# Last passes of 27 tiles, 34 slots for the backward gathers, and backward tiles summed four at a time over eight PSUM banks

### What is the reference?

```python
def _typed_pass(feat, W, bias, src_idx, dst_idx, etypes, norm_per_edge, n):
    proj = jnp.einsum('ni,rio->rno', feat, W)
    m = proj[etypes, src_idx] + bias
    m = m * norm_per_edge[:, None]
    return segment_sum(m, dst_idx, num_segments=n)

m_forward = _typed_pass(feat, Wf, forward_bias, src, dst, etypes, norm_f, n)
m_backward = _typed_pass(feat, Wb, backward_bias, dst, src, etypes, norm_b, n)
return s + s + self_bias + m_forward + m_backward      # s = feat @ loop_weight
```

### Which lines change?

Both last passes run 27 tiles instead of 34 (`ENDING`), and their last matmul and last addition count for the tiles left out. Backward, the second half of a pass has 17 slots of its own, in the staging buffer and in the weights' memory, and semaphores of its own, so that 34 gathers can be outstanding. Backward, TensorE waits for four tiles at once, then runs their four matmuls one after the other, and goes over all eight banks of PSUM instead of four. The last forward pass projects a bank after each tile instead of after every four, and its one-hot matrices for the next pass come after the projection.

```diff
+    ENDING = (E + NB * PADS) // P - (PASSES - 1) * TILES
+    assert HALF < ENDING <= TILES
...
+        IN_STAGE = R * D // (D + 1)
+        late_rows = stage[:, :, :].rearrange("p a f -> p (a f)")[:, 0:IN_STAGE * (D + 1)].rearrange("p (s c) -> p s c", c=D + 1)
+        last_rows = w_mem[:, KC * H + HC * D:KC * H + HC * D + (HALF - IN_STAGE) * (D + 1)].rearrange("p (s c) -> p s c", c=D + 1)
...
+        gathered_late = [sem(f"gathered_late{n}") for n in range(HALF)]
+        def slot_rows(backward, half, s):
+            if not (backward and half == 1):
+                return grow, s
+            return (late_rows, s) if s < IN_STAGE else (last_rows, s - IN_STAGE)
...
+            def gather(table, i, backward, first=False, tiles=TILES):
+                for half in range(2):
+                    for t in range(min(HALF, tiles - half * HALF)):
+                        at = TILES * i + half * HALF + t
+                        if not backward or (first and half == 0):
+                            pool.wait_ge(S["mm_done"], at + 1)
+                        elif not first:
+                            pool.wait_ge(S["mm_done"], at + 1 - HALF)
+                        if t == 0:
+                            pool.wait_ge(S["half_ready"], 2 * i + half + 1)
+                        pool.sem_inc(S["gather_go"], 1)
+                        rows, s = slot_rows(backward, half, t)
+                        done = gathered_late[t] if backward and half == 1 else gathered[t]
+                        g.indirect_dma_start(rows[:, s, 0:D], None, table,
+                                             bass.IndirectOffsetOnAxis(rows_i[:, half, t:t + 1], 0)).then_inc(done, 16)
             pool.wait_ge(S["pool_const"], 11)
             for a in range(2):
                 pool.wait_ge(stored[a], NB * 16)
-            with pool.Fori(0, PASSES) as i:
-                gather(table_f, i)
+            with pool.Fori(0, PASSES - 1) as i:
+                gather(table_f, i, False)
+            gather(table_f, PASSES - 1, False, tiles=ENDING)
             for a in range(2):
                 pool.wait_ge(stored[a], 2 * NB * 16)
-            with pool.Fori(PASSES, 2 * PASSES) as i:
-                gather(table_b, i)
+            g.memset(late_rows[:, :, D:D + 1], 1.0).then_inc(S["pool_const"], 1)
+            g.memset(last_rows[:, :, D:D + 1], 1.0).then_inc(S["pool_const"], 1)
+            gather(table_b, PASSES, True, True)
+            with pool.Fori(PASSES + 1, 2 * PASSES - 1) as i:
+                gather(table_b, i, True)
+            gather(table_b, 2 * PASSES - 1, True, tiles=ENDING)
             pool.wait_ge(S["mm_done"], 2 * PASSES * TILES + HALF)
...
-                    if i is not None and k == 4:
+                    if i is not None and k == 4 and following is not None:
                         one_hots(i + 1, 0)
+                if i is not None and following is None:
+                    one_hots(i + 1, 0)
                 if i is not None:
                     one_hots(i + 1, 1)
                     skip_runtime_bounds_check_because="the block is masked to six bits and clamped to the last one")
                 return blocks
-            def add_tile(i, t, blk):
+            def add_tile(i, t, blk, count=1, banks=ring):
                 dve.wait_ge(S["mm_done"], TILES * i + t + HALF + 1)
                 dve.wait_ge(S["added"], TILES * i + t + 4)
                 to = acc[:, bass.ds(blk, 1), :].rearrange("p a c -> p (a c)")
-                v.tensor_tensor(to, ring[t % 4][:, 0:D + 1], to, ALU.add).then_inc(S["added"], 1)
+                v.tensor_tensor(to, banks[t % len(banks)][:, 0:D + 1], to, ALU.add).then_inc(S["added"], count)
             def self_loop(i, at):
...
                 dve.wait_ge(S["h_ready"], 2 * i + 2)
                 v.tensor_tensor(hb, hb, bias_bc[:, 2, :], ALU.add).then_inc(S["h_ready"], 1)
-            def add_tiles(i, between=None, at=None):
+            def add_tiles(i, between=None, at=None, tiles=TILES, banks=ring):
                 for half in range(2):
                     blocks = load_blocks(i, half)
-                    for s in range(HALF):
+                    for s in range(min(HALF, tiles - half * HALF)):
                         t = half * HALF + s
-                        add_tile(i, t, blocks[s])
+                        add_tile(i, t, blocks[s], TILES - t if t == tiles - 1 else 1, banks)
                         if between is not None:
                             between(t)
                         if t == SELF_AT and at is not None:
...
-            with dve.Fori(SPLIT + 2, PASSES) as i:
+            with dve.Fori(SPLIT + 2, PASSES - 1) as i:
                 add_tiles(i, None, i)
+            add_tiles(PASSES - 1, None, PASSES - 1, ENDING)
             def fold_scales(d):
...
-            with dve.Fori(PASSES, 2 * PASSES) as i:
+            def add_backward(i, tiles):
                 def bias_on_the_way(t):
                     if t == SELF_AT:
                         fold_bias(0, i - PASSES).then_inc(S["h_ready"], 1)
-                add_tiles(i, bias_on_the_way)
+                add_tiles(i, bias_on_the_way, tiles=tiles, banks=bank)
+            with dve.Fori(PASSES, 2 * PASSES - 1) as i:
+                add_backward(i, TILES)
+            add_backward(2 * PASSES - 1, ENDING)
             dve.wait_ge(S["h_ready"], 3 * NB + 1)
...
+            def backward_pass(i, tiles):
+                for first in range(0, tiles, BURST):
+                    group = range(first, min(first + BURST, tiles))
+                    pe.wait_ge(S["onehots_ready"], 2 * i + group[-1] // HALF + 1)
+                    pe.wait_ge(S["added"], TILES * i + (4 if first == 0 else max(4, group[-1] - len(bank) + 5)))
+                    for t in group:
+                        half, s = t // HALF, t % HALF
+                        if half == 0:
+                            pe.wait_ge(gathered[s], 16 * i + 16 * PASSES + (16 if s < ENDING - HALF else 0))
+                        else:
+                            pe.wait_ge(gathered_late[s], 16 * i - 16 * PASSES + 16)
+                    for t in group:
+                        half, s = t // HALF, t % HALF
+                        rows, at = slot_rows(True, half, s)
+                        te.matmul(bank[t % len(bank)][:, 0:D + 1], onehot[:, half, s, :], rows[:, at, :],
+                                  start=True, stop=True).then_inc(S["mm_done"], TILES - t if t == tiles - 1 else 1)
             pe.wait_ge(S["wb_in"], KC * 16)
             pe.wait_ge(S["loop_in"], KC * 16)
-            def forward_pass(i, odd, turn_next):
+            def forward_pass(i, odd, turn_next, between=4, tiles=TILES):
                 n = i + NB
                 pe.wait_ge(S["xt_ready"], n + 2)
...
                     if k == TURN_AT and turn_next:
                         turn_block(n + 1, 1 - odd)
                     project_bank(n, k, odd)
-                    for t in range(2 + 4 * k, 2 + 4 * k + 4):
+                    for t in range(2 + between * k, 2 + between * (k + 1)):
                         sum_tile(i, t)
+                for t in range(2 + between * PB, tiles):
+                    sum_tile(i, t, count=TILES - t if t == tiles - 1 else 1)
             with pe.Fori(0, SPLIT // 2) as j:
                 for a in range(2):
...
             with pe.Fori(SPLIT // 2, (NB - 1) // 2) as j:
                 for a in range(2):
                     forward_pass(2 * j + a, (a + NB) % 2, True)
-            forward_pass(NB - 1, (2 * NB - 1) % 2, False)
-            with pe.Fori(PASSES, 2 * PASSES) as i:
-                for t in range(TILES):
-                    sum_tile(i, t)
+            forward_pass(NB - 1, (2 * NB - 1) % 2, False, 1, ENDING)
+            pe.wait_ge(S["pool_const"], 13)
+            pe.wait_ge(S["proj_out"], 2 * NB * PB + 2)
+            pe.wait_ge(S["h_ready"], 2 * NB + 1)
+            with pe.Fori(PASSES, 2 * PASSES - 1) as i:
+                backward_pass(i, TILES)
+            backward_pass(2 * PASSES - 1, ENDING)
             def router(i, odd):
                 pe.wait_ge(S["xt2_ready"], i + 2)
```

More of the change, by code:

```diff
@@ L79, in gnn_ffn_kernel @@
     ROW_SHARE = 10
+    BURST = 4
     MERGE_SHARE = 11
@@ L354, in _ @@
             g.memset(grow[:, :, D:D + 1], 1.0).then_inc(S["pool_const"], 1)
-            def gather(table, i):
-                for t in range(TILES):
[L359 to L368, removed]
+            def gather(table, i, backward, first=False, tiles=TILES):
[13 more added lines that the diff above has]
+                                             bass.IndirectOffsetOnAxis(rows_i[:, half, t:t + 1], 0)).then_inc(done, 16)
             pool.wait_ge(S["pool_const"], 11)
@@ L373, in _ @@
                 pool.wait_ge(stored[a], NB * 16)
-            with pool.Fori(0, PASSES) as i:
-                gather(table_f, i)
+            with pool.Fori(0, PASSES - 1) as i:
+                gather(table_f, i, False)
+            gather(table_f, PASSES - 1, False, tiles=ENDING)
```

(16 more changed lines are left out.)

### What does the profiler show before the change?

How to read it: one execution, slowest core, us unless ns; L and a number is a source line. 1 busy time by engine, 2 the same in 40 slices (tenths; PEclk the granted TensorE clock), 3 DMA queues, 4 the chain that set the end, 5 groups by cost and what they waited for, 6 DMA issues and landing times.

```text
span 5398.4 us, 70215 instructions
## 1 busy us (share of the span) xinstructions
PE 4622.7 (86%) x11956; PEld 2310.9 (43%) x11956; DVE 2959.8 (55%) x7628; ACT 2123.5 (39%) x4933; POOL 3200.2 (59%) x3350
## 2 busy tenths in 40 slices
PE   8999978777777778778876888889999898987899
PEld 4444444444444444445443333333333333333666
DVE  8999747666666666677434333333333333333552
ACT  3444445444444444435443333333333333332721
POOL 0000047777777777777776777777777777776000
PEclk9999989999999999999997555555555555555899
DMA  6333344444444454444545333333333333335000
GB/s 204 148 149 154 148 167 156 149 148 157 150 150 152 155 163 158 155 154 155 188 151 117 105 105 105 105 105 105 105 105 105 105 105 105 105 105 88 0 28 20
DMA packets 223500, 679.12 MB, mean 126 GB/s; under 512 B 59750, under 2 KB 91044, under 8 KB 198299
## 3 DMA queue, kind: packets, MB, share of 16 engines
q0 software_dynamic: 159936, 436.95, 28.9%
q1 hardware_dynamic: 63450, 241.12, 11.5%
HBM read 463.02 MB, written 214.80 MB: 126 GB/s over the span
## 4 chain that ended last, share of the span: by engine, by line
PE 39%; POOL 24%; DMA 18%; issue 11%; DVE 5%; POOLq 1%; DVEq 1%; ACT 1%; SPq 0%; ACTq 0%
POOL g_mem L367 24%; PE bank L1152 17%; PE bank L1205 15%; DMA g_mem<-table_f,rows_i 12%; DMA g_mem<-table_b,rows_i 5%; PE bank L1290 3%; PE bank L1277 3%; DVE acc_mem L917 2%; POOLq L361 1%; DVEq L907 1%; PE bank L1144 1%; DVE h_mem L730 1%; DVE h_mem L724 1%; POOLq L366 0%; DMA w_mem<-in_wf 0%
## 5 line engine op out<-in xcount | busy, mean ns | idle before, releaser
L1205 PE MATMUL bank<-g_mem,oh_mem 128*128 128x257 f32 x6664 | 2822.9, 532 | 690.1 <-DMA g_mem<-table_f,rows_i 333.6
L917 DVE TENSOR_TENSOR acc_mem<-bank,acc_mem 128x257 f32 x3332 | 1417.1, 425 | 2067.3 <-PE bank L1205 1794.7
L1205 PEld LDWEIGHTS bank<-g_mem,oh_mem 128*128 128x128 f32 x6664 | 1363.7, 243 | 2261.5 <-DVE acc_mem L917 1475.7
L367 POOL DMA_INDIRECT g_mem<-table_f,rows_i x1666 | 1621.3, 973 | 1141.3 <-issue 904.8
L367 POOL DMA_INDIRECT g_mem<-table_b,rows_i x1666 | 1576.5, 946 | 533.0 <-issue 458.3
L418 ACT ACTIVATE oh_mem<-iota_f,loc_f 128x128 f32<-128x128 f32 x3332 | 993.8, 387 | 1591.8 <-DVE loc_f L891 1587.0
L1152 PE MATMUL bank<-w_mem,xts 128*128 128x512 f32 x3136 | 1463.3, 607 | 11.7 <-DMA w_mem<-in_wf 6.0
L435 ACT ACTIVATE stage<-bank 128x512 f32<-128x512 f32 x784 | 461.4, 594 | 1321.3 <-PE bank L1152 1308.8
L1152 PEld LDWEIGHTS bank<-w_mem,xts 128*128 128x128 f32 x3136 | 603.2, 195 | 581.3 <-issue 545.9
L421 ACT ACTIVATE oh_mem<-oh_mem 128x2176 f32<-128x2176 f32 x196 | 395.4, 2017 | 6.2
L730 DVE TENSOR_TENSOR h_mem<-h_mem 128x256 f32<-128x256 f32 x904 | 321.4, 419 | 0.0
(11 more groups left out here) (175 smaller groups left out, 1207.3 us busy)
## 6 DMA issues: line engine op xcount, KB each, us to landing
table_f<-stage SPq DMA_DIRECT2D x98, 1024.0 KB, 3.8
table_b<-stage SPq DMA_DIRECT2D x98, 1024.0 KB, 4.4
g_mem<-table_f,rows_i POOLq DMA_INDIRECT x1666
g_mem<-table_b,rows_i POOLq DMA_INDIRECT x1666
out<-h_mem SPq DMA_DIRECT2D x48, 128.0 KB, 1.7
w_mem<-in_wf SPq DMA_DIRECT2D x4, 1024.0 KB, 12.6
w_mem<-in_wb SPq DMA_DIRECT2D x2, 2048.0 KB, 13.9
h_mem<-in_x SPq DMA_DIRECT2D x2, 1536.0 KB
```

Source lines behind the costliest of these rows:

```text
L367: g.indirect_dma_start(grow[:, s, 0:D], None, table, bass.IndirectOffsetOnAxis(rows_i[:, half, s:s + 1], 0)).then_inc(gathered[s], 16)
L917: v.tensor_tensor(to, ring[t % 4][:, 0:D + 1], to, ALU.add).then_inc(S["added"], 1)
L1205: te.matmul(ring[t % 4][:, 0:D + 1], onehot[:, half, s, :], grow[:, s, :], start=True, stop=True).then_inc(S["mm_done"], 1)
```

### How fast was the old version?

| | |
|---|---|
| time, median of 3 | 5399.85 us (5399.47 to 5402.18) |
| the profiled execution's own time | 5400.1 us |
| its span | 5398.4 us |
| TensorE busy | 86% of the span |
| GpSimd busy | 59% |
| VectorE busy | 55% |
| ScalarE busy | 39% |
| forward sums, 1300 to 2600 us: granted clock, DMA share | 0.97, 0.49 |
| backward sums, 2900 to 4860 us: granted clock, DMA share | 0.57, 0.36 |

### What happened to the run time?

Run time went down by 0.5%.

The changed kernel takes 5374.43 us (median of 5 runs, 5372.87 to 5375.77) against 5399.85 us before (5399.47 to 5402.18). That is 25.4 us less; the ratio is 0.995 with a 95% interval of 0.9939 to 0.9962.

A forecast was written before the change was run, and what follows sets the result against it. The prediction took GpSimd's gather every 1.25 us to set the pace where the change acts, with gains only at the stream ends: 5399.9 - 9 (backward end) - 20 (middle) = 5371 us, between 5358 and 5382.

The forecast's parts named there:

- the end of the backward stream: End of the backward gathers: seven fewer padding gathers save 11.6 us, the last burst gives 2.4 us back, net 9 us.
- the middle: Between forward and backward streams: store wait mostly goes, 5.82 us wait goes, a wait for indices replaces them; 20 us gain.
- No gain per backward tile: Backward passes: GpSimd's gather every 1.25 us sets the pace; slots, banks and bursts of four can't shorten it.
- seven padding tiles at 1.65 us of transfer each: End of the backward stream: the pile stays but sits seven tiles lower, 11.6 us less.
- a last burst of three tiles: End of the backward stream: three tiles start only when all have landed, 1.19 us each, giving 2.4 us back.
- Padding tiles pile up because all their descriptors read one row: Padding gathers: 128 descriptors read one row, so a tile costs about 1.65 us of transfer, not 1.25.
- folding would end 12 to 15 us earlier: Middle, on VectorE: folding ends 12 to 15 us before 2911 us, so the second backward pass starts near 2910, not 2930.
- The strongest way to the other side: Backward passes: burst waits add 0.1 us per tile, TensorE limits at 1.29 us, about 5437 us; chance of slower 0.09.

### Why was the prediction right?

The prediction was 5371 us (5358 to 5382), by 9 us at the end of the backward stream and 20 us in the middle, between the forward and the backward stream; measured are 5374.43 us, 25.4 us less than before. The mechanism was right, with one step in the middle that missed by 5 to 6 us. The main cause of the gain is the seven padding tiles that each of the two gather streams leaves out. With the short last passes alone the kernel took 5380.82 us against 5402.31 on the same chip (ratio 0.9962, where the whole change has 0.995), and with everything but the short last passes 5399.4 us (0.9997, no difference).

**No gain per backward tile: right.** The prediction held that GpSimd's gather every 1.25 us sets the pace and that slots, banks and bursts can't shorten it. Between 2960 and 4900 us both kernels issue 1552 gathers. With TensorE waiting for one tile at a time instead of four, the time was 5373.21 us (ratio 0.9946 against 0.995), the same within the intervals. The gather's own row shows 0.95 us of GpSimd however late the data comes, in one case 18.01 us later. The Trainium skill, Perfetto Trace Analysis, section "DMA Instruction — SWDGE (GPSIMD)", says that the profiler's end of such an instruction is the end of descriptor generation and not of the data movement. The trace agrees: 0.95 us in the row, 2.7 to 18 us until the data has landed.

**The end of the backward stream: 9 us forecast, 9.5 measured, partly by luck.** The forecast took 11.6 us from seven padding tiles at 1.65 us of transfer each, and gave 2.4 us back for a last burst of three tiles that starts only when all have landed. Of the measured 9.5 us, 8.75 us are the seven gathers of 1.25 us. The wait behind the last gather went from 14.66 to 13.64 us: the pile of padding gathers is lower, and the burst of three tiles gives a part back. With one tile at a time that wait was 12.95 us, so the pile shrank by 1.7 us beyond the gathers, where the forecast had 2.8, and the burst cost 0.7 us, where it had 2.4; the two misses cancel. The 0.7 us rests on single executions: with only the feed-forward weights loaded later, the wait was 14.08 instead of 13.64 us.

**Padding tiles pile up because all their descriptors read one row: right.** With padding that names 64 rows, the wait behind the last gather fell from 13.64 to 3.48 us, the DMA engines were 35% busy in the last backward pass (4915 to 4940 us), where they had been 94% busy with the single row (4932 to 4950 us), and the kernel took 5361.88 us against 5405.29.

**The middle: 20 us forecast, 14.4 measured. Here a step missed.** The order of the waits came out as said: the wait for the last stores shrank (20.29 to 7.98 us), the wait in the first backward pass went (5.82 us), and one ahead of the second pass took its place (7.69 us), since VectorE prepares those indices behind the folding. The step that failed is "folding would end 12 to 15 us earlier". It began 5.5 us earlier (2874.12 instead of 2879.62 us), and VectorE's first addition behind it came 7.2 us earlier (2903.91 instead of 2911.07). The prediction had counted on 8.75 us of gathers and on a lower pile. But from the last forward gather to the start of the folding it is 20.6 us after the change and 19.7 before; the last gather still lands after 18.01 us. Two parts of the change worked against each other there. With the whole change but 34 tiles in the last passes, the last forward gather landed after 21.47 us and folding began 24.0 us behind it, so the seven tiles did lower the pile, by 3.5 us. And with 34 tiles in both, that distance was 24.0 us with the rest of the change and 19.7 without, so the rest of the change raised it by 4.3 us, which the forecast had at nothing.

On top, the last forward gather was 2.4 us later than 2859.88 - 8.75 us, which is within what executions of these kernels differ by in stages that the edits don't touch (up to some 4 us). The feed-forward weights, which now load in this stretch, are not the reason: held back until the folding, the landing stayed at 17.83 us and the time at 5373.52 us. The last store of `table_b` (1 MB) is the likely one: the early projection has it issued near 2846 us instead of 2876, among the last forward gathers, and it took 16.1 us to land. No run moved it alone, so this is not shown. The padding row is the larger part of the late landing: with 64 rows, folding starts 8.9 us behind the last forward gather instead of 20.6.

**The strongest way to the other side did not come.** It had TensorE, at 1.19 us per tile at the half clock, turn into the limit. In the backward passes, from 2960 to 4900 us, no wait of GpSimd was longer than its usual 0.30 us. The bursts even took load off TensorE: four tiles in a burst took 3.55 to 3.66 us at a granted clock of 0.53 to 0.56, about 0.9 us per tile and not 1.29.

**The parts don't add up one by one.** The early projection starts the backward gathers at 2863 instead of 2880 us, but with 34 tiles in the last pass all of that turned into a 17.51 us wait ahead of the second pass, as folding waits for the last forward tile. With 27 tiles it is worth some 6 us: with only this undone, the ratio was 0.9964 instead of 0.995, the same as that of the short passes alone (0.9962). So the extra slots and the banks showed no gain of their own. They may still be what lets the early projection count: before, GpSimd had to stop after 21 gathers of the first backward pass until folding was over, and a kernel with the early projection but without the extra slots and banks was not run.

### What carries over to other kernels?

Where an engine issues at a fixed period, look for what can be left out of its stream before giving it more buffers. At a hand-over between stages, list every condition of the next stage (stores, folded sums, prepared indices): removing the longest wait moves the time only down to the second. Padding that all reads one address is not free even when its result is multiplied by zero; give padding keys different rows, or don't gather them.

### What did the runs show of the hardware?

128 descriptors of 1 KB that all read one row of HBM kept the DMA engines 80 to 90% busy at some 80 GB/s, against 35% at 105 GB/s for 64 different rows: about 1.65 us of transfer per gather (128 KB at 80 GB/s) where issuing takes 1.25. The landing of a gather grew from 2.8 us to 11.5 at the end of the backward stream and 18.0 at the end of the forward one, where other transfers stood beside it.

Four tiles behind one set of waits took TensorE less time than four alone, both at the full clock. Timeline of TensorE in the changed kernel, 8 matmuls (4 tiles), and then with one tile at a time, 2 matmuls (one tile):

```profile
3802.41 1.97 PE L1254 MATMUL bank<-stage,oh_mem 128*128 128x257 f32 x8 [1.41 <-DMA stage<-table_b,rows_i]
```

```profile
3804.76 0.67 PE L1254 MATMUL bank<-stage,oh_mem 128*128 128x257 f32 x2 [0.57 <-DVE acc_mem L942]
```

That is 0.49 us per tile in a burst and 0.67 alone. The Trainium skill, TensorE: Matmul & The Clock Gate, section "Architectural detail: the array is 16× 32×32, not 1× 128×128", says that TensorE's queue can pull weight loads ahead of matmuls in flight; that would hide them inside a burst. The shorter time agrees with it; another cause of the shorter time was not ruled out.

With bursts the granted clock in the backward passes was 0.76, with one tile at a time 0.58, and 0.56 before, on the same number of matmuls. TensorE stood still for longer stretches between bursts and was granted more of the full 2.4 GHz, not less. In the changed kernel the bursts alternate: at 3802.41 us, after 1.41 us of idle, one took 1.97 us at a granted clock of 1.00, and at 3807.40 us, after 3.02 us of idle, one took 3.55 us at 0.53, near 1.2 GHz; the same pattern stands from 3814 to 3829 us. The time did not change by it, since TensorE does not set it here.
